# Tokens 4p+t in place of 128t+p in a tile, and the router's constants and one batch's statistics placed later

### What is the reference?

```python
def layernorm(x): return (x - mean(x)) / sqrt(var(x) + 1e-5)

def attention(query, key, value, mask):
    q, k, v = query @ Wq + bq, key @ Wk + bk, value @ Wv + bv   # split into 16 heads
    w = softmax(where(mask, -inf, q @ k.T / sqrt(8)))
    return (w @ v) @ Wo + bo

def ffn(x):
    probs = softmax(x @ router_w + router_b)          # 9 columns
    top_v, top_i = top_k(probs, 2)
    gates = sum(one_hot(top_i) * top_v)
    y = gelu(x @ w1[e]) @ w2[e]                       # for e in 0..7
    return sum(gates[e] * y[e]) + gates[8] * x

x = x + attention(layernorm(x), ctx, ctx, mask)
x = x + ffn(layernorm(x))
```

### What does the change do?

Everything that maps tokens to partitions changes from 128t+p to 4p+t within a batch: the load of x (pieces of 2 KB for each partition in place of 512 B), the list of destinations `dest`, the load of `pairs` (4 KB in place of 1 KB; 2 KB in the two half chunks) and the store of the output (2 KB in place of 512 B; 1 KB in the half chunks). The statistics of batch 3 move from ahead of VectorE's first step to the step of tile 2 in batch 0, with their own refinement behind the step of tile 3; the block of router constants moves there too. ScalarE's seed for batch 3 follows the exponential of tile 3.

```diff
@@ -314,7 +314,7 @@
 
         @block.sync
         def _(sp):
-            xv = x.rearrange("b (t p) d -> b p t d", p=P)
+            xv = x.rearrange("b (p t) d -> b p t d", p=P)
             x4 = x_sb[:, :].rearrange("p (b t d) -> p b t d", b=B, d=D)
             sp.dma_start(x4[:, 0], xv[0]).then_inc(ld_x[0], 16)
             sp.dma_start(ctx_sb[:, :, :], ctx_in.rearrange("b k d -> k b d")).then_inc(ld_ctx, 16)
@@ -367,13 +367,15 @@
 
             for u in range(4):
                 sp.wait_ge(put[u], 16 * ((NJ - u + 3) // 4))
-            pv = pairs.rearrange("(t p c) d -> p t (c d)", p=P, c=2)
+            pv = pairs.rearrange("(b p t c) d -> b p t (c d)", b=B, p=P, c=2)
             for k, (a, z) in enumerate(CHUNKS):
-                sp.dma_start(pair_sb[:, a:z, :], pv[:, a:z, :]).then_inc(pair_in[k], 16)
-            ov = out.rearrange("b (t p) d -> p (b t) d", p=P)
+                b, t = divmod(a, TT)
+                sp.dma_start(pair_sb[:, a:z, :], pv[b, :, t:t + z - a, :]).then_inc(pair_in[k], 16)
+            ov = out.rearrange("b (p t) d -> b p t d", p=P)
             for k, (a, z) in enumerate(CHUNKS):
+                b, t = divmod(a, TT)
                 sp.wait_ge(out_ready, k + 1)
-                sp.dma_start(ov[:, a:z, :], out_sb[:, a:z, :]).then_inc(stored, 16)
+                sp.dma_start(ov[b, :, t:t + z - a, :], out_sb[:, a:z, :]).then_inc(stored, 16)
             sp.wait_ge(stored, 16 * len(CHUNKS))
 
 
@@ -419,7 +421,7 @@
             pool.memset(ex[:, :, HK:HKP], 0.0).then_inc(consts, 1)
             pool.iota(iota9i[:, :], [[1, E1]], base=0, channel_multiplier=0).then_inc(consts, 1)
             pool.iota(ebasei[:, :], [[REGION, E1]], base=0, channel_multiplier=0).then_inc(consts, 1)
-            pool.iota(dest[:, :], [[2 * P, NT], [1, 2]], base=0, channel_multiplier=2).then_inc(consts, 1)
+            pool.iota(dest[:, :], [[2 * S, B], [1, 2 * TT]], base=0, channel_multiplier=2 * TT).then_inc(consts, 1)
             pool.iota(thr_i[:, :], [[P, MAXT]], base=0, channel_multiplier=0).then_inc(consts, 1)
             pool.iota(jot_i[:, :], [[1, NJ]], base=0, channel_multiplier=0).then_inc(consts, 1)
 
@@ -568,7 +570,7 @@
             def seeds2(r):
                 act.wait_ge(stats_ready, r + 1)
                 ts = slots_of(r)[0]
-                seeds(seed2[:, ts], mv2[:, ts, 1], r + 3, seed_ready)
+                seeds(seed2[:, ts], mv2[:, ts, 1], r + 4, seed_ready)
 
             def norm2_again(r):
 
@@ -595,8 +597,8 @@
             act.mul(bqs_sb[:, :], bq_sb[:, :], QSCALE).then_inc(bqs_ready, 1)
             act.wait_ge(bqs_ready, 1)
             store_q(PRE_Q, PRE_Q % 2)
-            act.wait_ge(stats1_ready, B)
-            seeds(seed1[:, TT:NT], mv1[:, TT:NT, 1], 2, seed1_ready)
+            act.wait_ge(stats1_ready, B - 1)
+            seeds(seed1[:, TT:NT - TT], mv1[:, TT:NT - TT, 1], 2, seed1_ready)
             copy_fill(PRE_V, vtail[:, :], ps_t[PRE_V % 2][:, 0:2 * VB])
 
             def attn_t(i, par):
@@ -659,9 +661,11 @@
                 if t == 3 and kind == "last":
                     router_exp(n - 1)
                     ranks_out(n - 1)
+                if t == 3 and kind == "first":
+                    act.wait_ge(stats1_ready, B)
+                    seeds(seed1[:, NT - TT:NT], mv1[:, NT - TT:NT, 1], 3, seed1_ready)
                 if t == 0 and kind != "last":
-                    if kind == "first":
-                        act.wait_ge(shift1_ready, 2)
+                    act.wait_ge(shift1_ready, 2 if kind == "first" else 3)
                     store_xn(n + 1)
 
             act.wait_ge(consts, 9)
@@ -998,7 +1002,7 @@
                                          ALU.mult, ALU.mult).then_inc(ready, 1)
 
             def refine1(tiles, count):
-                dve.wait_ge(stats1_ready, 1 if count == 1 else B)
+                dve.wait_ge(stats1_ready, (1, B - 1, B)[count - 1])
                 refine(mv1, veps1, seed1, nt1, rstd1, shift1, tiles, seed1_ready, count, shift1_ready)
 
             def refine2(r):
@@ -1044,21 +1048,23 @@
             for b in range(B):
                 i = dve.tensor_scalar(v_sb[:, b, :, 0:DH], v_sb[:, b, :, 0:DH], validT[:, b:b + 1], None, ALU.mult)
             i.then_inc(v_ready, 1)
-            for b in range(1, B):
+            for b in range(1, B - 1):
                 stats1(b)
 
-            dve.wait_ge(consts, 14)
-            dve.wait_ge(ld_small, 16 * 4)
-            dve.tensor_copy(iota9[:, :], iota9i[:, :])
-            dve.memset(zero8[:, :], 0.0)
-            dve.tensor_copy(thr[:, :], thr_i[:, :])
-            dve.tensor_copy(jot[:, :], jot_i[:, :])
-            dve.tensor_scalar(padrows[:, D + 1:D + 2].bitcast(I32), dest[:, 0:1], 0, NTOK * TOPK, ALU.mult,
-                              ALU.add).then_inc(pads_ready, 1)
-            link(dve.tensor_copy(ebase[:, :], ebasei[:, :]))
-
-            link(dve.tensor_scalar(ebase[:, E:E1], ebase[:, E:E1], float(P), None, ALU.add))
-            link(dve.tensor_copy(nextrow[:, :], ebase[:, :]))
+            def router_constants():
+
+                dve.wait_ge(consts, 14)
+                dve.wait_ge(ld_small, 16 * 4)
+                dve.tensor_copy(iota9[:, :], iota9i[:, :])
+                dve.memset(zero8[:, :], 0.0)
+                dve.tensor_copy(thr[:, :], thr_i[:, :])
+                dve.tensor_copy(jot[:, :], jot_i[:, :])
+                dve.tensor_scalar(padrows[:, D + 1:D + 2].bitcast(I32), dest[:, 0:1], 0, NTOK * TOPK, ALU.mult,
+                                  ALU.add).then_inc(pads_ready, 1)
+                link(dve.tensor_copy(ebase[:, :], ebasei[:, :]))
+
+                link(dve.tensor_scalar(ebase[:, E:E1], ebase[:, E:E1], float(P), None, ALU.add))
+                link(dve.tensor_copy(nextrow[:, :], ebase[:, :]))
 
             def less_max(kind, n, t):
 
@@ -1154,8 +1160,10 @@
                 i = n * TT + t
                 less_max(kind, n, t)
                 if t == 0 and kind == "first":
-                    refine1(slice(TT, NT), 2)
+                    refine1(slice(TT, NT - TT), 2)
                     spread_v()
+                if t == 2 and kind == "first":
+                    stats1(B - 1)
                 if t == 2 and kind == "first":
                     dve.wait_ge(xb_ready, B)
                 if t == 3 and kind != "first":
@@ -1168,6 +1176,9 @@
                     weigh(i - 1, (t + 1) % 2)
                 if t == 1 and kind != "first":
                     refine2(n - 1)
+                if t == 3 and kind == "first":
+                    router_constants()
+                    refine1(slice(NT - TT, NT), 3)
                 if t == 3 and kind != "first":
                     place(n - 1)
```

### What does the profiler show before the change?

One profiled execution on the slowest core, in us unless ns is written; L12 is line 12 of the kernel. 1 busy time (PEld: TensorE's weight loads), 2 busy tenths in 40 slices (PEclk: granted clock), 3 DMA queues, 4 the chain that ended last, 5 costly groups with the idle time before them and its releaser, 6 DMA issues.

```text
span 235.1 us, 5330 instructions
## 1 busy us (share of the span) xinstructions
PE 197.0 (84%) x1515; PEld 166.0 (71%) x1518; DVE 151.9 (65%) x496; ACT 101.0 (43%) x209; POOL 101.4 (43%) x147
## 2 busy tenths in 40 slices
PE   7894799999998999999744939999999999999200
PEld 2452488878876887778732319999999999999200
DVE  3699949798889788998856603545555455554135
ACT  2511456677866786578563102333333333333000
POOL 8269101000207840782177782454545444444400
PEclk9999569999999999999985785999999999999855
DMA  3607995000001100110011412122222222220088
GB/s 102 179 0 316 285 336 149 1 3 0 3 1 41 42 0 3 38 39 3 1 53 44 141 42 54 52 72 67 64 66 62 68 62 68 57 58 5 3 273 263
DMA packets 20133, 18.31 MB, mean 78 GB/s; under 512 B 3207, under 2 KB 16576, under 8 KB 20111
## 3 DMA queue, kind: packets, MB, share of 16 engines
q1 hardware_dynamic: 16687, 13.91, 20.3%
q0 software_dynamic: 2272, 3.75, 5.0%
q10 hardware_dynamic: 1152, 0.37, 0.6%
HBM read 10.54 MB, written 8.43 MB: 81 GB/s over the span
## 4 chain that ended last, share of the span: by engine, by line
PE 58%; DVE 21%; ACT 7%; DMA 5%; issue 4%; POOL 2%; SPq 1%; POOLq 0%; DVEq 0%; ACTq 0%
PE ps_s L938 15%; PE ps_av L812 11%; PE ps_av L947 8%; PE ps_o L947 7%; PE ps_t L803 5%; DVE sc L1075 4%; DVE mx L1071 4%; DMA pair_sb<-pairs 3%; ACT ex L658 3%; PE ps_s L779 2%; PE ps_s L715 2%; PE ps_t L929 2%; ACT xn_sb L564 2%; POOL slots L473 2%; PE ps_o L791 1%
## 5 line engine op out<-in xcount | busy, mean ns | idle before, releaser
L520 POOL DMA_INDIRECT pairs<-yg,xg x39 | 38.2, 980 | 40.6 <-DVE yg L1219 39.5
L694 ACT ACTIVATE hT<-ps_s 128x512 f32<-128x512 f32 x39 | 23.3, 597 | 58.7 <-PE ps_s L938 58.7
L473 POOL DMA_INDIRECT slots<-rows,slot x32 | 31.6, 987 | 32.8 <-DVE slot L1137 24.6
L938 PE MATMUL ps_s<-xgT,w_now 128*128 128x128 f32 x312 | 43.2, 283 | 0.0
L812 PE MATMUL ps_av<-vbd,exT 128*128 128x99 f32 x320 | 40.3, 280 | 0.0
L812 PEld LDWEIGHTS ps_av<-vbd,exT 128*128 128x128 f32 x320 | 39.2, 199 | 1.4 <-issue 1.4
L938 PEld LDWEIGHTS ps_s<-xgT,w_now 128*128 128x128 f32 x312 | 39.6, 199 | 0.1
L1212 DVE COPY w_now<-w_sb 128x512 f32 x39 | 17.4, 447 | 19.5 <-issue 15.8
L1071 DVE TENSOR_REDUCE mx<-ps_s 128x8 f32<-128x616 f32 x32 | 25.4, 793 | 2.9 <-PE ps_s L779 2.5
L1075 DVE TENSOR_TENSOR sc<-ps_s,mx 128x616 f32<-128x616 f32 x32 | 25.6, 800 | 1.1
L658 ACT ACTIVATE ex<-sc 128x1232 f32<-128x1232 f32 x16 | 19.7, 1229 | 14.4 <-DVE sc L1075 14.2
(11 more groups left out here) (162 smaller groups left out, 242.5 us busy)
## 6 DMA issues: line engine op xcount, KB each, us to landing
xg<-slots SPq DMA_DIRECT2D x39, 65.0 KB, 1.8
pairs<-zeros SPq DMA_DIRECT2D x4, 512.0 KB, 4.4
w_sb<-in_L_ffn_w SPq DMA_DIRECT2D x1, 2048.0 KB, 11.2
pair_sb<-pairs SPq DMA_DIRECT2D x3, 512.0 KB, 5.0
x_sb<-in_x SPq DMA_DIRECT2D x4, 256.0 KB, 6.3
out<-out_sb SPq DMA_DIRECT2D x3, 256.0 KB, 3.0
pairs<-yg,xg POOLq DMA_INDIRECT x39, 2.2
slots<-rows,slot POOLq DMA_INDIRECT x32, 2.3
```

The lines of the kernel that those rows point to most:

```text
L473: pool.indirect_dma_start(slots, bass.IndirectOffsetOnAxis(ap=slot[k][:, t, c:c + 1], axis=0), rows[:, t, :], None, bounds_check=ROWS - 1, ...
L520: pool.indirect_dma_start(pairs, bass.IndirectOffsetOnAxis(ap=xg[:, u, D + 1:D + 2].bitcast(U32), axis=0), yg[:, u % 4, :], None, bounds_c ...
L694: act.activation(hT[:, u % 2, :], ps_h[u % 2], ACT.Gelu).then_inc(h_used, 1)
L938: m = pe.matmul(ps_h[par][:, P * c:P * (c + 1)], w1_now[:, par, P * c:P * (c + 1)], xgT[:, par, :], start=True, stop=True)
```

### How long did it take before?

| what | value |
|---|---|
| median of three runs | 236.95 us |
| the profiled execution: its own time / its span | 236.83 us / 235.1 us |
| mean granted TensorE clock | 0.912 |
| busy PE / DVE / ACT / POOL | 84% / 65% / 43% / 43% |
| VectorE casts and copies of 9 to 39 elements at 18.27, 19.49, 20.72 and 22.17 us | 1.22, 1.25, 1.23, 1.00 us |
| VectorE cast of 16 elements at 19.42 us, small operations in the first refinement | 0.15 us, 0.16 to 0.19 us |
| GpSimd: xb_sb, four additions of 128x512, from 18.19 us | 4.94 us |
| pair_sb loads of 512 KB, median from issue to landing | 5.0 us |
| x_sb loads of 256 KB, likewise | 6.3 us |
| out stores of 128 KB, likewise | 1.9 us |

### What did the forecast say?

VectorE was taken to bound the kernel near the start. The terms -6.3 - 1.8 + 1.2 + 2.2 + 0.3 - 0.7 = -5.1 us gave 231.9 us, range 229.3 to 234.6.

### Did it help?

Change in run time: -0.59%.

| | before | after |
|---|---|---|
| median of 20 runs | 236.41 us (234.22 to 237.38) | 235.08 us (233.69 to 237.9) |
| ratio | | 0.9941, 95% interval 0.9914 to 0.9968 |
| the profiled execution: its own time / span | 236.83 / 235.1 us | 235.22 / 233.3 us |
| mean granted TensorE clock | 0.912 | 0.927 |
| packets of the DMA queues | 20133 | 15781 |

By the ratio the kernel is 0.6% faster; its median lies 0.5 us above the top of the predicted range (234.6 us). Four of the twenty executions after the change (237.4 to 237.9 us) lie over 1.5% above the fastest and are left out of the ratio, none of before is; over all twenty the means are 236.16 and 235.43 us, 0.7 us apart.

What follows compares the result with a forecast made beforehand.

Steps and rivals of the forecast that it cites:

- The first tile starts 6.3 us earlier: Start: batch 3's statistics (1.2 us) and the router constants (5 us) move behind VectorE's first reduction; -6.3 us.
- The first refinement beside GpSimd's additions loses 0.3 us: Start of batch 0: the first refinement now runs beside GpSimd's additions and may lose 0.3 us.
- TensorE's wait nearly vanishes, so its clock stays up and gives 1.8 us: First tile: TensorE's 4.48 us wait nearly vanishes, the clock stays up through its products; -1.8 us.
- The moved statistics of batch 3 put back 1.2 us, the router's constants with that batch's refinement 2.2: VectorE after tiles 2 and 3, without idle time: statistics +1.2 us; eight constant operations and five of second refinement +2.2 us.
- The first pair load and the last store gain 0.7 us together, VectorE's 5.9 us at the end stay, the load of x gains nothing: End: pieces four times as long shorten first landing and last store, -0.7 us; VectorE's 5.9 us stay; x gains nothing.
- The forecast's strongest way to the other side: Moved constants meet GpSimd work, each cast over a microsecond, clock falls, batch 0 delay eats the start: about 237 us.

### Why was the prediction wrong?

The forecast was 231.9 us (229.3 to 234.6), 5.1 us less than the 236.95 us then known; 235.08 us came, 1.3 us less than the 236.41 us of twenty executions. The main cause is that GpSimd's four additions of 128x512 now met the refinement, the five small operations of VectorE that turn the variances of x into scale and shift: they took 3.6 us in place of 1.0, and TensorE, waiting 3.3 us behind them, ran its next products (exponentials times values) at half clock, 4.43 us in place of the 2.37 that they take at the full clock. With those additions begun 4.1 us later and nothing else changed, the kernel took 230.94 us, ratio to before 0.979 (0.975 to 0.982).

Point by point:

- *The first tile starts 6.3 us earlier.* Right: VectorE's first reduction moved from 23.20 to 17.00 us.
- *The first refinement beside GpSimd's additions loses 0.3 us.* This step failed: it lost 2.6. The price stood in the profile of before, where a 9-element cast beside the same additions took 1.22 us; the prediction used it for the constants and gave what moves up into their place 0.3 us, though it meets the same neighbour. Nor had the quick cast of 0.15 us run without GpSimd, as the prediction read it: it began at 19.42 us, amid the additions (18.19 to 23.13), just where the first of them gave way to the second. Each slow operation, before and after, ended 0.02 to 0.04 us behind the end of an addition: a delayed operation paid the rest of the addition that it met, here up to 1.2 us. Without the additions beside it the refinement took 1.0 us. The Trainium skill, "GPSIMD Engine Reference", section "Key points", says that GpSimd shares its SBUF interfaces with VectorE and contends with instructions that run in a two-port mode or have two SBUF inputs. The trace agrees: the product of two SBUF operands took 1.19 us beside the additions, while VectorE's reductions from PSUM took 0.79 us with or without them.
- *TensorE's wait nearly vanishes, so its clock stays up and gives 1.8 us.* This step failed by what it rested on: the wait moved and was 3.3 us. The granted clock was 0.68 and 0.50 in the stretches from 24 to 32 us, and from the second tile's reduction to the third's passed 7.85 us in place of 6.89, another 1.0 lost. With the additions begun later the wait was 0.92 us, the clock stayed at 1.0, and that stretch took 5.11 us: the 1.8 us forecast. With 40 small matmuls in the gap and the slow refinement left alone it took 4.82 us, the products 2.37 and the kernel 233.33: that part was the clock. That filling a wait keeps the clock up is not a rule: in the kernel before, with 18 more warming matmuls in its 4.5 us wait, the clock fell at about 30 us all the same.
- *The moved statistics of batch 3 put back 1.2 us, the router's constants with that batch's refinement 2.2.* Right in kind, somewhat too much: 0.8 and 1.8 were measured. With the additions late and the constants computed by GpSimd instead, that step was 0.8 us shorter.
- *The first pair load and the last store gain 0.7 us together, VectorE's 5.9 us at the end stay, the load of x gains nothing.* The 0.7 us came: 14.57 to 13.86 us from the last scatter to the end, and 13.83 with the token map alone. Its parts were in part luck: from issue to VectorE's first addition of pairs passed 3.84 us in place of 4.06, the last store took 2.10 in place of 2.31, and the other 0.28 us came out of VectorE's additions, 5.66 us in place of 5.94, which the prediction held fixed. x arrived 0.25 us sooner and nothing came of it.

The sum with what was measured is -6.2 + 2.6 + 1.0 + 0.8 + 1.8 - 0.7, about -0.7, where -5.1 was forecast. Of the 4.4 us between them the refinement has 2.3 and the clock 2.8; the moved blocks cost 0.8 less than forecast. In the two profiled executions another 1.1 us lie in the first expert tiles, where the clock was lower before; that is no effect shown of the change, for with the token map alone the same eight matmuls took 1.92 us as before. By its parts, the ratio to before was 0.9977 (0.9942 to 1.0011) with the token map alone and 0.9955 (0.9925 to 0.9985) with the order alone, 0.9941 with both. That the order pays about 1 us on average although batch 1 begins at 45.57 us in the traces of before and after alike fits the clock, which fell elsewhere in each trace: with the order alone batch 1 began 1.5 us earlier and lost it at 51 us. How much of it is the order and how much the clock isn't settled; the kernel before with TensorE kept busy, which was to tell (1.0019, 0.9983 to 1.0055), lost its clock all the same.

The forecast's strongest way to the other side had the moved constants meet GpSimd and the clock fall, at 237 us. GpSimd as the neighbour and the fall of the clock were right, the operations that paid were not: the moved casts and copies of the constants ran undisturbed (0.15 to 0.18 us each), and what was moved up in time, not what was moved back, paid.

### What carries over to other kernels?

When work is pulled forward, list what now runs beside it on the other engines (here GpSimd beside VectorE), and price a small operation on SBUF by the neighbour's instruction as well as by its own length: here 0.17 us became 1.19. Moving the neighbour by one wait brought 4.1 us (235.08 to 230.94), three times what the whole change had. Moved work that landed in steps without idle time was paid at two thirds of its length or all of it (0.8 of 1.2 us, 1.8 of 1.8). A saving below a microsecond needs many executions, since one trace holds the clock's luck of another microsecond.

### What did the runs show of the hardware?

- GpSimd's four additions took 4.94 us beside the refinement and 4.96 us away from it: the delay fell on VectorE alone. VectorE's slow operations ended 0.02 to 0.04 us behind the end of an addition, in both kernels, while its reductions from PSUM, a 16-element cast that began between two additions (0.15 us) and an operation on one element for each partition (0.15 us, at 21.98 us before) were not delayed.
- TensorE's clock can differ at the same instant between executions of nearly the same work: the eight matmuls at 141.9 us took 1.92 us in the trace of before and 1.06 in that of after, where GpSimd's scatters had coincided to 0.01 us and TensorE's warming had ended 0.6 us apart. The twenty executions of the changed kernel have mean granted clocks of 0.921 to 0.949 and times of 237.9 to 233.7 us. The Trainium skill, "TensorE: Matmul & The Clock Gate", section "What's actually happening", says that the number of slow matmuls of one kernel varies from run to run; the executions of the changed kernel agree.
- A TensorE kept busy until 27.5 us still had its clock lowered, at about 30 us, at the end of the second of two waits, of 0.53 and 0.92 us (products 3.63 us), where it kept it through waits of 0.27 and 0.92 us in the changed kernel with the additions late.
- Pieces four times as long shortened the pair loads of 512 KB from 5.0 to 4.6 us and the stores of 256 KB from 3.0 to 2.3 us (medians of three from issue to landing; 4.6 and 2.5 us with the token map alone), while x's four loads kept their 6.3 us.
